# First attention layer: values as the stationary operand, probabilities scaled on GpSimd before they are transposed

**Profile.** How to read it: one execution, slowest core, us unless ns; L and a number is a source line. 1 busy time by engine, 2 the same in 40 slices (tenths; PEclk the granted TensorE clock), 3 DMA queues, 4 the chain that set the end, 5 groups by cost and what they waited for, 6 DMA issues and landing times. The chain is left out here.

```text
span 1102.2 us, 27449 instructions; the slowest of 8 cores (1081.1 to 1102.2 us)
## 1 busy us (share of the span) xinstructions
PE 1023.7 (93%) x9756; PEld 933.1 (85%) x9756; DVE 754.9 (68%) x2632; ACT 687.1 (62%) x1761; POOL 576.4 (52%) x559
## 2 busy tenths in 40 slices
PE   3899999999998889999999999999999998678997
PEld 3789999999996778989898988888998998566886
DVE  2777766776534688777777786888767864469765
ACT  2457766666532677867778777786786762356540
POOL 1122311232125697778768786688677831446441
PEclk9689989989977899999999999999999998889999
DMA  6003322110113222322234234243231123323100
GB/s 149 7 24 70 90 84 61 56 40 29 40 38 106 59 78 79 87 62 61 85 104 114 66 83 133 54 116 96 79 91 57 42 74 110 143 83 99 39 10 20
DMA packets 92425, 80.41 MB, mean 73 GB/s; under 512 B 12290, under 2 KB 85124, under 8 KB 91524
## 3 DMA queue, kind: packets, MB, share of 16 engines
q1 hardware_dynamic: 82404, 72.17, 22.6%
q10 hardware_dynamic: 9504, 5.44, 2.0%
q0 software_dynamic: 384, 1.05, 0.3%
HBM read 52.66 MB, written 14.42 MB: 61 GB/s over the span
## 5 line engine op out<-in xcount | busy, mean ns | idle before, releaser
L1381 POOL TENSOR_TENSOR b_sb_probs<-b_sb_probs,b_sb_r_sum 128x384 f32<-128x384 f32 x128 | 107.2, 864 | 102.0 <-DVE b_sb_r_sum L1661 101.7
L1488 ACT ACTIVATE b_sb_probs<-b_sb_probs,b_sb_neg_top 128x192 f32<-128x192 f32 x256 | 113.0, 443 | 6.6 <-DVE b_sb_neg_top L1630 6.3
L61 PE MATMUL psum<-b_sb_fT_lo,b_sb_w_hi 128*128 128x256 f32 x352 | 101.7, 289 | 0.0
L476 POOL TENSOR_TENSOR a_qk_rows<-a_q_cos,a_q_sin 128x320 f32<-128x320 f32 x16 | 14.0, 874 | 165.0 <-DVEq L705 165.0
L63 PE MATMUL psum<-b_sb_fT_hi,b_sb_w_hi 128*128 128x256 f32 x352 | 98.8, 281 | 0.0
L62 PE MATMUL psum<-b_sb_fT_hi,b_sb_w_lo 128*128 128x256 f32 x352 | 98.7, 280 | 0.0
L61 PE MATMUL psum<-b_sb_w_lo,b_sb_hT_hi 128*128 128x512 f32 x192 | 84.5, 440 | 2.6 <-DVE b_sb_qk_sin L1612 1.6
L570 ACT ACTIVATE a_probs<-a_probs,a_neg_top 128x128 f32<-128x128 f32 x256 | 78.2, 394 | 2.3 <-DVE a_neg_top L713 2.1
L1630 DVE CUSTOM_DVE_ANT_0 b_sb_probs<-psum,b_sb_mask 128x192 f32<-128x192 f32 x256 | 73.5, 353 | 5.6 <-PE psum L1851 5.5
L63 PE MATMUL psum<-b_sb_w_hi,b_sb_hT_hi 128*128 128x512 f32 x192 | 77.1, 401 | 0.0
L62 PE MATMUL psum<-b_sb_w_hi,b_sb_hT_lo 128*128 128x512 f32 x192 | 76.6, 399 | 0.0
(11 more groups left out here) (319 smaller groups left out, 3748.9 us busy)
## 6 DMA issues: line engine op xcount, KB each, us to landing
Y<-b_sb_y SPq DMA_DIRECT2D x64, 128.0 KB, 2.1
b_sb_kT<-b_sb_kT SPq DMA_DIRECT2D x31, 256.0 KB, 3.3
b_sb_rope_in<-b_rope SPq DMA_DIRECT2D x16, 256.0 KB, 3.2
b_sb_res<-Y SPq DMA_DIRECT2D x32, 128.0 KB, 2.8
b_sb_v_far<-b_sb_v_own SPq DMA_DIRECT2D x64, 64.0 KB, 2.1
b_sb_x_f<-Y SPq DMA_DIRECT2D x64, 64.0 KB, 2.1
b_sb_res_f<-Y SPq DMA_DIRECT2D x32, 128.0 KB, 3.0
b_sb_h_in<-Y ACTq DMA_DIRECT2D x60, 64.0 KB, 2.1
```

The source lines that it names most:

```text
L61: pe.matmul(out, w_hi, x_lo, start=first, stop=False)
L1381: pool.tensor_tensor(p, p, r, ALU.mult)\
L1488: ins = act.activation(probs[b][:, n // 2, :, n % 2, :], probs[b][:, n // 2, :, n % 2, :], ACT.Exp, bias=neg_top[b][:, n:n + 1], scale=-1. ...
```

**Timings so far.**

| | us |
|---|---|
| median of 3 runs | 1119.7 (1113.88 to 1119.74) |
| profiled execution: its time | 1103.95 |
| profiled execution: span of the slowest core | 1102.2 |
| TensorE matmul busy | 1023.7 (93% of the span) |
| VectorE busy | 754.9 (68%) |
| ScalarE busy | 687.1 (62%) |
| GpSimd busy | 576.4 (52%) |
| last store of the first layer starts | 321.6 |
| first layer: 32 divisions and 32 reciprocals on VectorE | 9.3 and 6.5 (292 and 202 ns each) |

**Task.**

```python
h = layernorm(x, g1, b1)
q = (h @ Wq + bq)   # 16 heads of 16
k = (h @ Wk + bk)   # 4 heads of 16, each shared by 4 query heads
v = (h @ Wv + bv)   # 4 heads of 16
q, k = rope(q), rope(k)
scores = q @ k.T / sqrt(16)
valid = (col <= row) & (row - col < 64)
attn = softmax(where(valid, scores, -1e9))
out = (attn @ v).reshape(B, T, 256)
x = x + (out @ Wo + bo)
x = x + gelu(layernorm(x, g2, b2) @ Wf1 + bf1) @ Wf2 + bf2   # 256 -> 1024 -> 256
```

**Modification.** The values of one group of heads, padded with zeros to 128 keys x 32, become the stationary operand, and the transposed probabilities (128 keys x 128 queries) move. The product of the four groups goes to four groups of 32 PSUM partitions and comes out already transposed, so the transposes of the output and their stage are gone. The row sum is taken by ScalarE with the exponential (`accum_out`), VectorE inverts it, and GpSimd multiplies the probabilities by it before they are transposed. The orders of all five engines and the fillers of the first pair are laid out anew.

```diff
 ORDER_A = {
-    "sp": [("load_r", 0, -1), ("vmove", 0, 0), ("consts", 0, 46), ("vmove", 1, 0), ("finish", 0, -3),
-           ("moments_y", 0, -2), ("load", 0, 2), ("vshift", 1, 0), ("load", 1, 2), ("vshift", 0, 1)],
-    "dve": [("moments_f", 0, -1), ("scores", 1, 0), ("norm_f", 0, -1), ("scores2", 1, 0), ("setup_a", 0, 6),
-            ("setup_f", 0, 0), ("down", 1, -2), ("turn_h", 0, 1), ("values", 0, 0), ("turn_f", 0, -1), ("norm", 1, 1),
-            ("moments_y", 0, -2), ("values2", 0, 0), ("turn_p", 1, 0), ("gelu", 0, -1), ("rope", 0, 1), ("gelu", 1, -1),
-            ("gelu", 2, -1), ("values", 1, 0), ("turn_h", 1, 1), ("gelu", 3, -1), ("values2", 1, 0), ("moments", 0, 2),
-            ("finish", 0, -2), ("moments", 1, 2), ("rope", 1, 1), ("scores", 0, 1), ("scores2", 0, 1), ("out", 0, 0),
-            ("down", 0, -1), ("turn_p", 0, 1), ("out", 1, 0), ("norm", 0, 2)],
-    "pe": [("turn_h", 1, 0), ("turn_p2", 1, -1), ("setup_a", 0, 6), ("up", 2, -2), ("up", 3, -2), ("values", 1, -1),
-           ("values2", 1, -1), ("turn_qk", 0, 0), ("project", 1, 0), ("scores", 0, 0), ("turn_o", 0, -1),
-           ("down", 0, -2), ("turn_o", 1, -1), ("turn_qk", 1, 0), ("out", 0, -1), ("turn_p", 0, 0), ("out", 1, -1),
-           ("scores", 1, 0), ("setup_f", 0, 0), ("down", 1, -2), ("turn_p2", 0, 0), ("values", 0, 0), ("turn_h", 0, 1),
-           ("turn_f", 0, -1), ("values2", 0, 0), ("turn_p", 1, 0), ("project", 0, 1), ("up", 0, -1), ("up", 1, -1)],
-    "act": [("rope", 0, 0), ("turn_p2", 1, -1), ("gelu", 1, -2), ("turn_h", 1, 0), ("gelu", 2, -2), ("gelu", 3, -2),
-            ("turn_qk", 0, 0), ("rope", 1, 0), ("turn_o", 0, -1), ("scores", 0, 0), ("turn_o", 1, -1),
-            ("turn_qk", 1, 0), ("scores2", 0, 0), ("turn_p2", 0, 0), ("scores", 1, 0), ("turn_h", 0, 1),
-            ("turn_f", 0, -1), ("scores2", 1, 0), ("setup_f", 0, 3), ("gelu", 0, -1)],
-    "pool": [("moments", 0, 0), ("kmove", 0, -1), ("with_bias", 0, -1), ("moments", 1, 0), ("moments_f", 0, -2),
-             ("with_bias", 1, -1), ("rope", 0, 0), ("kmove", 1, -1), ("moments_y", 0, -3), ("rope", 1, 0),
-             ("norm_f", 0, -2)],
+    "pe": [("project", 0, 0), ("up", 0, -2), ("values", 0, -1), ("turn_p", 1, -1), ("turn_h", 1, 0), ("up", 1, -2),
+           ("setup_f", 0, -1), ("up", 2, -2), ("turn_p2", 1, -1), ("turn_qk", 0, 0), ("up", 3, -2), ("project", 1, 0),
+           ("values", 1, -1), ("scores", 0, 0), ("out", 0, -1), ("out", 1, -1), ("turn_qk", 1, 0), ("down", 0, -2),
+           ("scores", 1, 0), ("setup_a", 0, 5), ("turn_h", 0, 1), ("down", 1, -2), ("turn_p", 0, 0), ("turn_f", 0, -1),
+           ("turn_p2", 0, 0)],
+    "act": [("scores", 1, -1), ("turn_f", 0, -2), ("turn_p2", 0, -1), ("scores2", 1, -1), ("rope", 0, 0),
+            ("gelu", 0, -2), ("turn_h", 1, 0), ("values", 0, -1), ("gelu", 1, -2), ("turn_p2", 1, -1), ("gelu", 2, -2),
+            ("gelu", 3, -2), ("turn_qk", 0, 0), ("setup_f", 0, 14), ("rope", 1, 0), ("values", 1, -1), ("scores", 0, 0),
+            ("turn_qk", 1, 0), ("scores2", 0, 0), ("turn_h", 0, 1)],
+    "dve": [("norm", 0, 1), ("down", 0, -2), ("scores", 1, 0), ("invert2", 0, 0), ("norm_f", 0, -1), ("scores2", 1, 0),
+            ("turn_h", 0, 1), ("norm", 1, 1), ("turn_f", 0, -1), ("invert", 1, 0), ("down", 1, -2), ("turn_p", 0, 0),
+            ("moments_y", 0, -2), ("moments", 0, 2), ("invert2", 1, 0), ("turn_p", 1, 0), ("rope", 0, 1),
+            ("gelu", 0, -1), ("moments", 1, 2), ("turn_h", 1, 1), ("setup_a", 0, 9), ("gelu", 1, -1), ("setup_f", 0, 0),
+            ("gelu", 2, -1), ("finish", 0, -2), ("gelu", 3, -1), ("rope", 1, 1), ("scores", 0, 1), ("out", 1, 0),
+            ("out", 0, 0), ("scores2", 0, 1), ("moments_f", 0, 0), ("invert", 0, 1)],
+    "pool": [("with_bias", 0, 0), ("kmove", 1, 0), ("moments_f", 0, -1), ("scale", 0, 0), ("moments", 1, 1),
+             ("scale2", 0, 0), ("scale", 1, 0), ("norm_f", 0, -1), ("scale2", 1, 0), ("rope", 0, 1),
+             ("moments_y", 0, -2), ("kmove", 0, 1), ("moments", 0, 2), ("rope", 1, 1), ("with_bias", 1, 1)],
+    "sp": [("vmove", 1, -1), ("load", 0, 2), ("finish", 0, -3), ("consts", 0, 42), ("vshift", 0, 0),
+           ("moments_y", 0, -2), ("vmove", 0, 0), ("load", 1, 2), ("load_r", 0, 0), ("vshift", 1, 0)],
 }


-FILL_A = {("turn_h", 0): 22, ("down", 0): 12, ("scores", 0): 1, ("turn_o", 0): 3, ("scores", 1): 1,
-          ("values", 1): 6}
+FILL_A = {("turn_h", 0): 22, ("down", 0): 12, ("scores", 0): 1, ("scores", 1): 1, ("values", 1): 6}


 def layer_a(nc, io, psum, sem, raw):
...
         qk_rows = [sb(f"qk_rows{b}", [P, A_HEADS + A_KV, A_ROW]) for b in both]
         qT = [sb(f"qT{b}", [P, 2, A_GROUP * A_WIN]) for b in both]
         kT = [sb(f"kT{b}", [P, A_WIN + P]) for b in both]
-        v_now = [sb(f"v_now{b}", [P, A_KV, A_HD + 1]) for b in both]
-        v_back = [sb(f"v_back{b}", [P, A_KV, A_HD + 1]) for b in both]
+        v_now = [sb(f"v_now{b}", [P, A_KV, 3 * A_HD]) for b in both]
+        v_back = [sb(f"v_back{b}", [P, A_KV, 3 * A_HD]) for b in both]
         probs = [sb(f"probs{b}", [P, A_HEADS, P]) for b in both]
         neg_top = [sb(f"neg_top{b}", [P, A_HEADS]) for b in both]
         pT = [sb(f"pT{b}", [P, A_HEADS, P]) for b in both]
+        row_sum = [sb(f"row_sum{b}", [P, A_HEADS]) for b in both]
         r_sum = [sb(f"r_sum{b}", [P, A_HEADS]) for b in both]
-        o_n = [sb(f"o_n{b}", [P, D]) for b in both]
         oT = [sb(f"oT{b}", [P, KC, P]) for b in both]

         x1 = sb("x1", [P, 2, D])
...
         y_out = sb("y_out", [P, 2, D])

         jobs = {"turn_h": ["h"], "project": ["qkv"], "turn_qk": ["qT", "kT"], "scores": ["s0", "s1", "s2", "s3"], "turn_p": ["p0", "p1"], "turn_p2": ["p2", "p3"],
-                "values": ["o0"], "values2": ["o1"], "turn_o": ["oT"], "out": ["wo"]}
+                "values": ["o"], "out": ["wo"]}
         jobs.update(turn_f=["f"], up=["u"], down=["y"], setup_a=["sa"], setup_f=["sf"])
         ring = Ring(sem, psum, "a1_ring", range(8), [(t, (job, b)) for name, t, b in turns(order["pe"], PAIRS)
                                                      if name in jobs and (t == 0 or not name.startswith("setup"))
...
                 ring.wait_drained(pool, t, ("kT", b))
                 ring.wait_last_full(pool, to_t, ("s3", to))
                 pool.tensor_copy(kT[to][:, 0:A_WIN], kT[b][:, P:P + A_WIN]).then_inc(k_moved[to], 1)
+
+            def scaled(t, b, half):
+
+                pool.wait_ge(r_sum_ready[half][b], t + 1)
+                for m in (2 * half, 2 * half + 1):
+                    heads = slice(4 * m, 4 * m + 4)
+                    pool.tensor_tensor(probs[b][:, heads, :], probs[b][:, heads, :],
+                                       r_sum[b][:, heads, None].broadcast_to([P, 4, P]), ALU.mult).then_inc(p_scaled[half][b], 1)
+
+            def scale(t, b):
+                scaled(t, b, 0)
+
+            def scale2(t, b):
+                scaled(t, b, 1)

             def moments_f(t, _):

...

                 ring.wait_full(act, t, ("qkv", b))

-                ring.wait_last_full(act, t, ("o1", b))
+                ring.wait_last_full(act, t, ("o", b))
                 act.wait_ge(v_moved[1 - b], 16 * t)
                 act.wait_ge(v_shifted[b], 16 * t)
-                act.activation(v_now[b][:, :, 0:A_HD],
+                act.activation(v_now[b][:, :, A_HD:2 * A_HD],
                                ring.out(t, ("qkv", b), A_QKV)[:, A_QK:].rearrange("p (h d) -> p h d", d=A_HD), ACT.Copy)\
                    .then_inc(v_ready[b], 1)

...

             def exps(t, b, ms):

+                act.wait_ge(r_sum_ready[ms[0] // 2][b], t)
                 for n, m in enumerate(ms):
                     ring.wait_drained(act, t, (f"s{m}", b))
                     for j in range(4):
                         h = 4 * m + j
                         ins = act.activation(probs[b][:, h, :], probs[b][:, h, :], ACT.Exp,
-                                             bias=neg_top[b][:, h:h + 1], scale=-1.0)
+                                             bias=neg_top[b][:, h:h + 1], scale=-1.0, accum_out=row_sum[b][:, h:h + 1])
                     ins.then_inc(p_ready[ms[0] // 2][b], 1)

             def scores(t, b):
...
                                              ring.out(t, (f"p{m}", b), 512).rearrange("p (i q) -> p i q", i=4), ACT.Copy),
                               (f"p{m}", b))

-            def turn_o(t, b):
-
-                ring.wait_full(act, t, ("oT", b))
-
+            def values(t, b):
+
+                ring.wait_full(act, t, ("o", b))
+                ring.wait_last_full(act, t, ("wo", b))
                 ring.read(t, act.activation(oT[b][:].rearrange("p j (h q) -> p h j q", h=2),
-                                            ring.out(t, ("oT", b), D).rearrange("p (h j q) -> p h j q", h=2, j=2), ACT.Copy),
-                          ("oT", b))
```

(108 more changed lines are left out.)

**Estimate beforehand.** TensorE was taken to bound the first layer: 33 us a pair less 5.5 plus 1 of waits gives 28.5; 4.5 saved over seven pairs, less some 2 at the start, takes 29 off 1119.7: 1091 us, range 1074 to 1110.

**Effect.** Run time went down by 4.4%.

The changed kernel is faster: the ratio of its time to that of the kernel before is 0.956, with a 95% interval of 0.941 to 0.971, so about 49 us off 1117.5. The median over all four of its runs, 1091.1 us, holds two (1108.7 and 1152.8 us) in which one die had a clock of 0.80 to 0.91; the ratio and the times given for the experiments leave such runs out, and the other two took 1060.9 and 1073.4 us. The two profiled executions took 1103.95 and 1060.91 us, 43 us apart.

The account below looks back on a forecast made before the run.

Parts of the forecast that it names:

- TensorE sets the pace and the four column groups run side by side: First layer: TensorE binds; value matmuls go from 3.5 to 1.2 us a tile, transposes save 0.45; 5.5 us a pair.
- The clock: First layer: TensorE at granted clock 0.90; 27.5 us a pair, somewhat less if gaps lift its clock, no size given.
- ScalarE close behind, with some new waits: First layer: row sums cost 3 to 3.5 us a pair, ScalarE about 25, 2.5 below TensorE; 1 us of new waits.
- GpSimd: First layer: eight added scalings of some 1.15 us, about 9 us a pair, 17 in all.
- VectorE: First layer: loses about 1.5 us a pair, from 24.06.
- The pair and the sum: First layer: a pair falls from 33 to 28.5 us; 4.5 saved over seven pairs, 31 us.
- Start and end: First layer: gain counted over seven pairs, less some 2 us at the start.
- The base of the total: Whole kernel: 29 us taken off 1119.7, giving 1091 us.
- The way to the other side: Value matmuls: column groups don't overlap, 0.11 us step; 0.9 us a pair saved, 2 us waits added; about 1128; slower 0.11.
- The orders, which the forecast took as given: First layer: queues in fixed order with a longer chain (exponential, reciprocal, scaling, transpose); 1 us of new waits a pair.

Follow-up runs that it names:

- the filler: Changed kernel plus 16 fp32 identity matmuls (128x128 stationary, 128 moving columns) ahead of each tile's value matmuls, results overwritten: 1113.6, 1114.9 and 1118.9 us.

**Why the forecast had the direction but fell short of the gain.**

The main cause: in the first layer the value matmuls with 17 moving columns cost TensorE 3.5 us a tile, and behind them its clock fell to half; with the values stationary in four column groups they take 1.02 us a tile and the clock stays full. A pair of tiles went from 34.2 us (at a mean clock of 0.90) to 28.0 to 28.5. With the old matmuls put back ahead of the new ones a pair took 37 to 38 us and the kernel 1144.5, against 1060.9 and 1073.4 for the changed kernel; with the same time put back as 128-column matmuls, 35.2 us and 1114.9, at full clock.

- **TensorE sets the pace and the four column groups run side by side: right.** The 32 records of a tile were forecast at 1.2 us, by the score matmuls that use four row groups, and took 1.02. The Trainium skill, "TensorEngine Tiling (Array Packing)", section "When to Use Tiling", describes this swap for a narrow moving operand, with a tiling factor of 4 at 32 columns. The trace agrees: 3.5 us became 1.02, 3.4 times. TensorE's busy time per pair at full clock went from 31.0 to 26.3 us, 4.8 less, where 5.5 were forecast.

- **The clock: the step that failed, a term that the sum put at nothing.** The forecast took a pair as 33 us with a clock of 0.90 and said only that gaps might lift the clock, with no size. The trace of the kernel before held the price: the same 302 or 303 records took 31.0 us at a clock of 1.00 and 34.2 at 0.90, so 3.1 to 3.2 us a pair, more than half of the 6 us that a pair gained. It wasn't gaps that lifted it: with the old matmuls back, TensorE was idle for 1.1 to 1.4 us a pair and the clock fell all the same. Before, the clock fell while TensorE was busy without a break, from 143.0 to about 146.4 us, right behind a run of 17-column matmuls that ended at 142.7, and on all eight cores each of 50 falls began within 1.1 us of the start of such a record. The run with the old matmuls brought the falls back, and the run with as much time in 128-column matmuls did not. The Trainium skill, "TensorE: Matmul & The Clock Gate", section "What's actually happening", says that half rate is the default of the gate and that activity of the array releases it. The two levels agree with this trace (0.50 and 1.00). But TensorE was busy in the rows before and during the fall at 143.0 us, so here the measurement decides: that the rows call the engine busy does not tell its clock.

- **ScalarE close behind, with some new waits: right, and a little dearer.** The forecast gave ScalarE 25 us a pair and 1 us of new waits; it is busy 25.6, and TensorE now idles 1.7 to 2.2 us a pair, most of it waiting for ScalarE's copy of the transposed queries (4.7 us in four waits from 133 to 260 us). With the row sums left out a pair took 26.4 us, with TensorE idle for 0.5. So the sum of the rows on ScalarE gives back about 1.6 to 2 us a pair of what TensorE had saved.

- **GpSimd: right; VectorE: not, at no cost that shows.** GpSimd was forecast at 17 us a pair and has 16.9. VectorE was to lose about 1.5 us, and its divisions (1.2 us a pair) are gone, but it is busy 24.7 to 24.8 us and not 24.3 to 24.4. Two of its instructions that run while GpSimd works became longer: from 100 to 230 us on the cores 3 and 6 one of the two normalisations of 128x256 ahead of the feed-forward takes 1.29 us and not 0.41 in five of nine pairs, and a 128x2 instruction takes 0.92 and not 0.17 in all nine. In the kernel before GpSimd was idle beside both.

- **The pair and the sum.** The pair came out at 28.0 to 28.5 us where 28.5 was forecast, and that is in part luck. The 33 us taken for a pair was the length of the stretch that was cut out, which holds 291 matmul records; a whole pair holds 302 or 303 and took 34.2. So the base was 1.2 us too low and the clock's 3.2 were missing, while the work removed (4.8, not 5.5) and the new waits (1.7 to 2.2, not 1) came out worse than forecast. Where the old pair ran at 0.90 the gain is therefore about 6 us and not 4.5. Over the five pairs from the third to the eighth projection of tile 0, it is 25 to 31 us on the cores 0, 3 and 6 (5.0 to 6.2 a pair), against 22.5 forecast.

- **Start and end.** What lies ahead of these five pairs and behind them gained 8 to 21 us of the first layer's 34 to 47, where two more pairs less the 2 us lost at the start make 7. The two ends compare only together, because the values of tile 0 now come behind the next projection. The third pair begins 4 to 13 us earlier. On the cores 0 and 6 that is not the clock, which had been at half for 32.8 and 20.5 us by then, before for 29.9 and 19.7; on core 3 it had been for 13.7 and not 27.3. The second pair begins at 41 to 48 us, before at 52 to 55, and with the old matmuls put back still at 43 to 47, so this part does not come from the value matmuls. Whether it is the new orders, the fillers or only that shift of the values was not tested apart.

- **The base of the total.** The forecast of 29 us met 43 between the two profiled executions (1103.95 and 1060.91 us), and 1091 us with a low end of 1074 met 1060.9 and 1073.4. The 1091 started from the median of 1119.7, while every row came from the execution of 1103.95 us, and the same kernel took 1100.3 and 1102.4 us later. Of the 30 us between 1091 and 1060.9, 16 are this base and 14 the gain.

- **The way to the other side (column groups that don't overlap, at the old step of 0.11 us): did not happen.** The records step at 0.032 us.

- **The orders, which the forecast took as given, are a condition of the gain.** The same form with the old orders, the new stages put in where their operands allowed, took 1219.7 us: 50 us a pair with TensorE busy 33 to 34, at a clock of 0.80 to 0.81. That gives the orders no share in the gain of a steady pair: before, TensorE was busy for all of its 34.2 us, so other orders alone had no idle time to take there (whether they could have kept the clock up was not tried). It says that the longer chain of exponential, inversion, scaling and transpose has to be hidden behind other work.

What stays open: why in the kernel before the runs of 17 columns brought no fall in some pairs (on one core the pair from 81.4 to 112.4 us ran at 1.00 with the same matmuls), and what in these runs brings the fall: the filler's operand was the identity, so it differed from the old matmuls in its data as well as in its columns.

**What to carry to other kernels.**

Cut a stage into whole periods (here the 33 us between two round times held 291 records, and a period 302 in 34.2 us) and read the granted clock beside each: two periods with the same records and different lengths give the price of the clock, and it belongs in the sum when a change removes what runs ahead of a fall. When an operand is narrow, make it the stationary one in column groups; but count what the new place of the normalisation costs the other engines (here 0.09 us for each of 32 row sums a pair), since the next engine may stand close behind (here ScalarE with 25.6 us a pair behind TensorE with 26.3). And lay the stages out again with such a change: a longer chain in an old fixed order can cost more than the change saves.

**What the runs showed of the hardware beyond the forecast.**

- TensorE's clock can fall to half while the engine is busy in every row: 0.50 from 143.0 to about 146.4 us behind 17-column matmuls on 128x128 stationaries, and 1.00 behind 3.7 us of 128-column matmuls with the same number of records.
- An accumulator output makes a 128x128 exponential's step 0.39 us instead of 0.30. The added 0.09 us are about half of the 0.18 to 0.20 us that the rows give the accumulator read behind it.
- GpSimd scales 128x512 in 1.04 us with a factor broadcast along each head; the add of two plain tensors of that size took 1.29 us.
- A VectorE instruction can take three to five times as long while GpSimd works: 1.29 us and not 0.41 for 128x256 beside a scaling of 128x512, 0.92 and not 0.17 for 128x2 beside an add of 128x512.
